# A floor by absolute values on ScalarE for three of eight chunks, and a barrier between prefix ranges replaced by named waits

### What is the reference?

```python
def act_quant(x):
    scale = 127.0 / jnp.clip(jnp.max(jnp.abs(x), axis=-1, keepdims=True), 1e-05)
    return jnp.clip(jnp.round(x * scale), -128, 127) / scale
def bit_linear(x, w):
    xq = x + jax.lax.stop_gradient(act_quant(x) - x)
    wq = w + jax.lax.stop_gradient(weight_quant(w) - w)
    return jnp.einsum('bsd,hd->bsh', xq, wq)
h = bit_linear(x, w1)                       # x: (2, 8192, 1024), w1: (4096, 1024)
h = depthwise_conv1d(h.transpose(0, 2, 1), conv_w, conv_b).transpose(0, 2, 1)
return bit_linear(jax.nn.silu(h), w2)       # the activations of h are quantized again
```

```python
xn = (x - mu) / jnp.sqrt(var + 1e-05) * ln_g + ln_b
B_proj = x_proj @ W_B.T * dt.mean()         # 16 states
x_mean = causal_conv(B_proj, A_mean)        # over the whole sequence
```

### Which lines change?

A new helper `floor_tri_act` finds the remainder that `floor_sub` finds, by folding: nine Abs activations with bias -128 or -128.25 first and then -64 to -0.5, done twice with different first bias, and five VectorE operations that combine both results. In the chunk loop, chunks 1, 4 and 7 of each round go through it in two halves of 512 columns, with one scratch for both; the other five stay with `floor_sub`. Ten columns with the biases are set once. The squares in `range_pipeline` alternate between two buffers. In the loop over the three prefix ranges, a range starts behind a list of operations of the range before, in place of the barrier.

```diff
+    def floor_tri_act(out_sl, u_sl, sA, sB, after, final=-127.0):
+        cb = lambda i: colw[:, 24 + i:25 + i]
+        a = act(sA, u_sl, AF.Abs, bias=cb(8), after=after)
+        for i in range(8):
+            a = act(sA, sA, AF.Abs, bias=cb(i), after=[a])
+        b = act(sB, u_sl, AF.Abs, bias=cb(9), after=after)
+        for i in range(8):
+            b = act(sB, sB, AF.Abs, bias=cb(i), after=[b])
+        c_ = vts(sB, sB, 0.25, None, ALU.is_ge, after=[b])
+        w = vtt(sB, sA, sB, ALU.mult, after=[a, c_])
+        e = vts(sA, sA, 0.5, None, ALU.add, after=[w])
+        f = vstt(sA, sB, -2.0, sA, ALU.mult, ALU.add, after=[e])
+        return [act_f := vstt(out_sl, u_sl, final, sA, ALU.add, ALU.subtract,
+                              after=[f])]
...
+                sq_sl = sb_st.ap()[:, (k % 2) * 256:(k % 2) * 256 + gw]
...
-                sq = act(sb_st.ap()[:, 0:gw], bank.ap()[:, 0:gw], AF.Square,
-                         after=[hi, lo])
+                sq = act(sq_sl, bank.ap()[:, 0:gw], AF.Square,
+                         after=[hi, lo] + smm[-4:-3])
...
-                m3 = mmo(ps[4].ap()[0:1, 0:gw], sb_o1f.ap(), sb_st.ap()[:, 0:gw],
+                m3 = mmo(ps[4].ap()[0:1, 0:gw], sb_o1f.ap(), sq_sl,
                          k == 0, k == KD - 1, after=[sq, m2])
...
+    pq_dep = list(ph0)
     for pq in range(3):
-        rp = range_pipeline(d_xp, pq * TOWN, TOWN, P.bar())
+        rp = range_pipeline(d_xp, pq * TOWN, TOWN, pq_dep)
...
+        pq_dep = rc + lc[-1:] + cr + [zbc] + bp[-1:] + btk[-1:]
...
+    _fb = [-64.0, -32.0, -16.0, -8.0, -4.0, -2.0, -1.0, -0.5, -128.0, -128.25]
+    fbm = []
+    for i, v in enumerate(_fb):
+        fbm.append(P.op(V, lambda e, c=colw[:, 24 + i:25 + i], vv=v: e.memset(c, vv),
+                        after=ph6b if i == 0 else fbm[-1:]))
+    ph6b = ph6b + fbm[-1:]
...
+    hq_act = []
...
-            fl = floor_sub(bigb[:, gq * 1024:gq * 1024 + 1024],
-                           xhf[:, uo:uo + 1024],
-                           xhf[:, 6176:7200], xhf[:, 7200:8224], [w1b])
+            if gq % 3 == 1:
+                f1 = floor_tri_act(bigb[:, gq * 1024:gq * 1024 + 512],
+                                   xhf[:, uo:uo + 512],
+                                   sb_st2.ap()[:, 1040:1552], sb_st2.ap()[:, 1552:2064],
+                                   [w1b] + hq_act[-1:])
+                f2 = floor_tri_act(bigb[:, gq * 1024 + 512:gq * 1024 + 1024],
+                                   xhf[:, uo + 512:uo + 1024],
+                                   sb_st2.ap()[:, 1040:1552], sb_st2.ap()[:, 1552:2064],
+                                   [w1b] + f1)
+                hq_act = f2
+                fl = f1 + f2
+            else:
+                fl = floor_sub(bigb[:, gq * 1024:gq * 1024 + 1024],
+                               xhf[:, uo:uo + 1024],
+                               xhf[:, 6176:7200], xhf[:, 7200:8224], [w1b])
```

### Where does the old version spend its time?

One profiled execution on the slowest core, in us unless ns is written; L12 is line 12 of the kernel. 1 busy time (PEld: TensorE's weight loads), 2 busy tenths in 40 slices (PEclk: granted clock), 3 DMA queues, 4 the chain that ended last, 5 costly groups with the idle time before them and its releaser, 6 DMA issues.

```text
span 9798.0 us, 47184 instructions; the slowest of 8 cores (9757.4 to 9798.0 us)
## 1 busy us (share of the span) xinstructions
PE 2901.6 (30%) x12144; PEld 1442.9 (15%) x12144; DVE 3491.3 (36%) x6308; ACT 859.5 (9%) x1765; POOL 438.1 (4%) x452
## 2 busy tenths in 40 slices
PE   3535453114556343333022201102011011002454
PEld 1121212001233331222000101001011010001121
DVE  0111111111121212223133476685765766733212
ACT  0111110111000120000100101001011010010000
POOL 0000000000000000000000021110110111100000
PEclk9955555555688556666555656556566565555677
DMA  1010101010001101110211000000000000021111
GB/s 33 23 43 27 40 30 39 27 29 32 34 34 37 43 13 30 30 30 21 65 37 32 12 16 5 12 13 9 11 5 12 14 7 11 7 88 43 42 60 57
DMA packets 184910, 283.14 MB, mean 29 GB/s; under 512 B 76689, under 2 KB 139371, under 8 KB 180229
## 3 DMA queue, kind: packets, MB, share of 16 engines
q1 hardware_dynamic: 179528, 263.35, 8.7%
q0 software_dynamic: 5120, 16.78, 0.6%
HBM read 223.21 MB, written 55.10 MB: 28 GB/s over the span
## 4 chain that ended last, share of the span: by engine, by line
DVE 34%; PE 26%; DMA 20%; issue 10%; ACT 5%; SPq 2%; DVEq 1%; POOL 1%; ACTq 0%; POOLq 0%
PE ps L240 20%; DVE a_xh L261 7%; PE ps L243 6%; DVE a_xh L257 4%; DMA a_xh<-w 4%; DMA a_st<-s_logat 3%; DVE a_xh L249 2%; DVE a_w L249 2%; DVE a_st L261 2%; DMA s_rows<-t_tiny 2%; DMA s_wlo<-a_wr 2%; ACT a_st L269 2%; SPq L82 2%; DMA a_st<-s_sz 2%; DVE a_xl L249 2%
## 5 line engine op out<-in xcount | busy, mean ns | idle before, releaser
L261 DVE SCALAR_TENSOR_TENSOR a_xh<-a_xh 128x1024 f32<-128x1024 f32 x512 | 663.9, 1297 | 54.7 <-DVE a_xh L257 1.9
L243 PE MATMUL ps<-c_id,a_xtm 128*128 128x128 f32 (+3 forms) x728 | 274.7, 443 | 830.1 <-DMA s_wlo<-a_wr 317.9
L243 PE MATMUL ps<-c_id,a_xh 128*128 128x128 f32 (+1 forms) x536 | 238.3, 445 | 844.2 <-DVE a_xh L249 577.9
L240 PE MATMUL ps<-a_xtm,a_w 128*128 128x258 bf16 x2048 | 294.5, 289 | 617.6 <-DVE a_xtm L261 448.2
L240 PE MATMUL ps<-a_xh,a_w 128*128 128x512 bf16 (+2 forms) x1664 | 379.9, 391 | 319.9 <-DMA s_xp<-a_st 120.1
L240 PE MATMUL ps<-a_st,c_o1f 128*1 128x256 f32 (+3 forms) x992 | 410.0, 528 | 87.3 <-DMA a_st<-s_x 43.4
L249 DVE TENSOR_TENSOR a_xl<-ps,a_xh 128x256 bf16<-128x256 f32 (+1 forms) x264 | 110.0, 417 | 886.3 <-ACT a_xh L269 886.3
L257 DVE TENSOR_SCALAR a_xh<-a_xh 128x1024 f32<-128x1024 f32 x512 | 394.7, 771 | 55.5 <-DVE a_xh L261 1.4
L249 POOL TENSOR_TENSOR a_xh<-a_xl,t_bt 128x256 f32<-128x256 f32 x256 | 298.2, 1193 | 2123.7 <-DMA t_bt<-s_rows 1381.0
L243 PE MATMUL ps<-c_id,t_tiny 2*128 2x2 f32 (+6 forms) x54 | 12.4, 231 | 1258.4 <-DMA t_tiny<-s_rows 1256.0
L240 PE MATMUL ps<-t_bt,a_st 128*128 128x16 f32 x1024 | 228.3, 374 | 320.0 <-ACT a_st L269 320.0
(11 more groups left out here) (172 smaller groups left out, 4396.0 us busy)
## 6 DMA issues: line engine op xcount, KB each, us to landing
a_st<-s_logat SPq DMA_DIRECT2D x64, 512.0 KB, 3.9
a_xh<-w SPq DMA_DIRECT2D x64, 512.0 KB, 3.9
a_xh<-w SPq DMA_DIRECT2D x16, 2048.0 KB, 8.2
a_xtm<-xp SPq DMA_DIRECT2D x48, 512.0 KB, 4.8
s_hq<-a_big POOLq DMA_DIRECT2D x64, 256.0 KB, 3.7
a_xh<-s_hq SPq DMA_DIRECT2D x128, 128.0 KB, 3.2
a_st<-s_x SPq DMA_DIRECT2D x64, 129.0 KB, 3.2
s_xp<-a_st SPq DMA_DIRECT2D x8, 1025.0 KB, 4.8
```

The lines of the kernel that those rows point to most:

```text
L240: e.matmul(o, l, r, start=s1, stop=s2), after=after)
L243: return P.op(T, lambda e, o=out, i=in_, d=ident: e.transpose(o, i, d), after=after)
L261: e.scalar_tensor_tensor(o, x, s, y, op0=p0, op1=p1), after=after)
```

### What were the times without the change?

| what | value |
|---|---|
| time, median of 3 runs | 9807.81 us (9797.96 to 9813.53) |
| profiled execution | 9799.56 us |
| its span on the slowest core | 9798.0 us |
| spans of the eight cores | 9757.4 to 9798.0 us |
| VectorE busy | 3491.3 us (36%) |
| TensorE busy | 2901.6 us (30%) |
| ScalarE busy | 859.5 us (9%) |
| GpSimd busy | 438.1 us (4%) |
| mean of a matmul with ones, `ps<-a_st,c_o1f 128*1 128x256 f32` (+3 forms) | 528 ns |
| VectorE / ScalarE / GpSimd busy in 6056 to 6222 us (the chunks of one round) | 147.48 / 3.30 / 43.88 us |
| granted TensorE clock over the span | 0.605 |

### Faster or slower?

Change in run time: +4.3%.

The changed kernel took 10226.81 us (median, 10214.23 to 10264.16), the kernel before beside it 9807.48 us. The ratio is 1.0427 with a 95% interval of 1.0409 to 1.0444: 419 us slower.

A forecast was written before the change was run, and what follows sets the result against it. The prediction took VectorE, alone carrying the FFN loop's quantization chunks, as the bound. It summed 9808 + 420 (changed chunks) + 35 (late squares) - 18 (freed barrier) = 10245 us, range 10140 to 10340.

The forecast's parts named there:

- the price of a chunk: FFN loop: a changed chunk costs 37.0 us against 19.5, +17.5 us, times 24 is +420 us.
- the work on ScalarE is what costs: FFN chunks, closing operations issued later: ScalarE's work costs as such, time at or above 9800 us; no chance given.
- VectorE cannot run on, so a changed chunk costs the sum of both engines: FFN chunk loop: VectorE waits for ScalarE's last Abs in each half; 18.5 us a half, 37.0 a chunk.
- ScalarE's chain: Each half of a changed chunk: eighteen dependent activations of 0.72 us, 0.1 us apart, make 14.8 us.
- ScalarE starts the squares for the next round's layer norm late, and the sums over them keep VectorE waiting: End of a round: sums come roughly 5 us behind VectorE, seven times, +35 us.
- without the barrier two ranges start sooner by 9 us each: Prefix ranges: loads and transposes run under the state scan; VectorE's 9.1 us idle goes at two boundaries, -18 us.
- the second square buffer brings nothing: Prefix ranges: no gain, as squares wait for their own split and TensorE's transposes stay behind the last sum.
- The other side that the prediction named: FFN loop: VectorE works through later chunks during ScalarE's chain, losing 12.7 us of work per changed chunk; near 9490 us.

### Why was the prediction right?

Direction and size were forecast: 10245 us with a range of 10140 to 10340, against 10226.81 measured (+419 us where +437 was said). The mechanism was the one forecast too. That the sum came within 18 us owes a little to luck: the price of a chunk was 34 us too high in all, and 17 us of other costs were missing.

The main cause of the measured outcome is that VectorE stood still while ScalarE did the work taken from it. A round rounds its activations in eight chunks of 1024 columns. In 24 of the 64 chunks this rounding, the floor, went to 36 activations on ScalarE, in four chains of nine, and the operations on VectorE that use their result stand in its program order ahead of the next chunk. VectorE waited 48 times, 700.4 us in total, for an activation, and its own work shrank by only 277 us. The rival, that the work on ScalarE is what costs, fell: with the same 864 activations and only the dependent operations put later in VectorE's order (with other chunks of the round, a second scratch and four input slots to allow it) the kernel took 0.9801 of the time of before, 195 us less, in place of 1.0427, and VectorE waited 29.1 us for activations.

- The step "VectorE cannot run on, so a changed chunk costs the sum of both engines" held: a changed chunk took 36.39 us and an unchanged one 20.30, +16.1 us where +17.5 was forecast; 24 of them make 386 us, not 420. The term that was a little too large is ScalarE's chain: eighteen activations were put at 0.82 us each with their gap, with 0.3 us of handoffs 15.1 us a half, and VectorE's wait was 14.54 us. The duration was right (721 ns against an estimated 0.72 us); what was off is the gap, since activations followed each other every 0.80 us, and the second of the two chains starts without waiting for the first. The Trainium skill, on the page "ScalarE: Activation LUTs", section "What ACT_TABLE_LOAD costs", gives about 280 ns plus 0.833 ns per column for an activation with a pointer as bias. From this I estimate 707 ns for 512 columns; the trace has 721 and 713.
- Left out of the forecast: it priced all 24 chunks alike, but the last chunk of a round, which GpSimd has nothing to do beside, took VectorE 18.98 us before and not 20.30. Moving that one costs 1.3 us more, 11 us over eight rounds.
- The step "ScalarE starts the squares for the next round's layer norm late, and the sums over them keep VectorE waiting" held: VectorE's idle time there was 5.5 to 6.7 us, seven times, 41 us where 35 was forecast. With chunks 0, 3 and 6 on ScalarE in place of 1, 4 and 7 that idle time was gone, and the ratio fell from 1.0427 to 1.0369.
- The step "without the barrier two ranges start sooner by 9 us each" held: the stages ahead of the rounds ended 17.9 us sooner in the mean of the cores, 18 was forecast. The change with the floor put back on VectorE alone took 0.9985 (0.9970 to 1.0000) of the time of before.
- The step "the second square buffer brings nothing" held: the splits inside a range came every 3.31 us both before and with it. The reason given, that each square waits for its own split and TensorE's next transposes stay behind the last sum, was not tested by itself.
- The sum of the terms as measured is 386 + 11 + 41 - 18 = 420 us, against 419. In one round it is 48.3 + 1.3 + 5.9 = 55.5 us, which is what a round grew by. With chunks 0, 3 and 6 on ScalarE both costs of the last place go, and a round shrank by 7.4 us.
- The other side that the prediction named, some 9490 us if VectorE worked on through later chunks during ScalarE's chain, was a fair sketch of what the change lacks: with that order built in the kernel came to 9650 us beside 9840 for the kernel before, so 195 us were gained by the ratio where the forecast of this other side has 318. Three waits of VectorE come to 136 us, about what is missing: 66 us more than before for GpSimd, mostly 2.7 us after the start of each changed chunk, 29 us for ScalarE's last chain of a round, and again some 41 us for the squares behind it.
- A scratch shared by both halves was part of the loss: with a second one a changed chunk took 32.74 us in place of 36.39, and the ratio was 1.0376. The chains were still waited for, 350 us for the first halves and 262 for the second.

### What carries over to other kernels?

Moving work to an idle engine pays only if the engine that is relieved has other work in its program order ahead of the operation that takes the result back; otherwise the chunk costs the sum of both engines, and lower busy time goes with a longer kernel. So compare the new engine's whole dependent chain, handoffs included, with the work that stands between its start and the first operation that waits for it, and issue that operation late. Look also at what the "idle" engine did next: here the squares of the following round queued behind the last chain.

### What did the runs show of the hardware?

Activations that depend on each other through a semaphore and run on the same engine followed every 0.80 us at 721 ns of duration, over a chain of nine; the set-up of the kernel before had shown a gap of 0.1 us between two short ones. No table was loaded for Abs: 27 table loads before and after.

GpSimd's four multiplications of a chunk took 3.03 us while VectorE waited for ScalarE, and 4.91 us in the kernel before beside VectorE's floor. VectorE's own operations were longer in those stretches too (two at 1.02 against 0.69 us and two at 1.56 against 1.23 us), and GpSimd's mean fell from 1193 to 1077 ns. VectorE's four make up the 1.3 us by which a chunk with GpSimd beside it (20.30 us) is longer than the last one of a round (18.98 us). So a VectorE that waits while GpSimd works saves 1.3 us of its own, which the measured 16.1 us of a changed chunk already contain; it is too little to matter beside two waits of 14.5 us.
